# A fast-weight recurrence: state product with 128 moving columns, chunks of 16 rows, a state for each quarter

## What was changed

The chunk is now 16 rows, and after each chunk its part is added to the state: TensorE makes the part of 16 rows (`make_state`, in steps 8 to 15 and 16 to 47), ACT takes it from PSUM and GpSimd adds it to the other of two state buffers. The state product is done from step 16 on. Its moving operand is the states of two positions at once, 128 columns, so that half as many matmuls are issued, and the two halves of the accumulator are added to the row by two updates with a reciprocal masked by side (`rm`). The exponentials are masked by head by multiplying with a masked identity (`Ih`) on TensorE, and no longer by DVE. Keys and values keep two chunks in SBUF, and loads and stores are issued step by step instead of at the start.

```diff
-    SC, HC = 16, 32
-    NL = SL // SC
+    SC, NL = 16, 4
...
-    WS, EQ = 640, 16 * 34
-    MR, RT0, NR = 8, 14, 16
+    WS, EW, EQ = 640, 144, 2 * 144
+    PB, NB, NMK = 8, 4, 16
     with Stage(nc, "recur") as st:
-        K = [st.sb(f"K{a}", [CP, SL, FD]) for a in range(2)]
-        U = [st.sb(f"U{a}", [128, NL, 16, FD]) for a in range(2)]
+        K = [st.sb(f"K{a}", [CP, 2 * SC, FD]) for a in range(2)]
...
-        R = [st.sb(f"R{a}", [128, TG, FD]) for a in range(2)]
-        Ks = [st.sb(f"Ks{q}", [128, 2 * MR, FD]) for q in range(2)]
-        Us = [st.sb(f"Us{q}", [128, 2 * MR, FD]) for q in range(2)]
-        pr = st.sb("pr", [CP, HC, FD])
-        W = [st.sb(f"W{a}", [128, 2, WS]) for a in range(2)]
-        E = [st.sb(f"E{a}", [128, 4 * EQ]) for a in range(2)]
-        par2 = st.sb("par2", [128, 2])
+        R = [st.sb(f"R{q}", [128, 4, 32, FD]) for q in range(2)]
+        Ks = [st.sb(f"Ks{q}", [128, PB, 2, FD]) for q in range(2)]
+        Us = [st.sb(f"Us{q}", [128, PB, 2, FD]) for q in range(2)]
+        made = [st.sb(f"made{q}", [128, 2, 4, FD]) for q in range(2)]
+        pr = st.sb("pr", [CP, SC, FD])
+        W = [st.sb(f"W{a}", [128, WS]) for a in range(2)]
+        E = [st.sb(f"E{a}", [128, 8 * EW]) for a in range(2)]
+        Ih = st.sb("Ih", [128, 2, 128])
+        par16 = st.sb("par16", [128, 16])
...
-                    V.tensor_reduce(par[:], c.ident[:].rearrange("p (s k) -> p k s", k=k), AX.X, ALU.add).then_inc(s_own[0], 1)
+                V.tensor_reduce(par8[:], c.ident[:].rearrange("p (s k) -> p k s", k=8), AX.X, ALU.add).then_inc(s_own[0], 1)
+                V.tensor_reduce(par16[:], c.ident[:].rearrange("p (s k) -> p k s", k=16), AX.X, ALU.add).then_inc(s_own[0], 1)
                 dve.wait_ge(s_own[0], len(zeros) + 2)
+                V.tensor_reduce(side[:], par16[:].rearrange("p (w k) -> p w k", w=2), AX.X, ALU.add).then_inc(s_own[0], 1)
+                for h in range(2):
+                    V.tensor_copy(Ih[:, h, h::2], c.ident[:, h::2]).then_inc(s_own[0], 1)
+                dve.wait_ge(s_own[0], len(zeros) + 5)
...
+                    def store(k, a, z):
+                        t0, tg = GROUPS[a]
+                        r = slice(k * SC + 4 * z, k * SC + 4 * z + 4)
+                        for p in (slice(0, 112), slice(112, 2 * tg)):
+                            sp.dma_start(hs[i].rearrange("s t h d -> (t h) s d")[bass.ds(half * (2 * HT) + 2 * t0 + p.start, p.stop - p.start), r, :],
+                                         Hh[a][p, r, :]).then_inc(s_out, 16)
...
                     state_rows(1)
-                    load(sp, s_in[2], i, half, 2)
-                    load(sp, s_in[3], i, half, 3)
-                    store(0)
-                    state_rows(2)
-                    state_rows(3)
-                    store(1)
-                    store(2)
-                    if following:
-                        sp.wait_ge(s_out, 64 * 3)
-                        load(sp, s_pre, *following, 0)
-                    store(3)
+                    for k in range(NL):
+                        if k:
+                            for a in range(2):
+                                sp.wait_ge(s_mx[a], k * SC)
+                        if 1 <= k <= 2:
+                            state_rows(NB * k + 1)
+                        nxt = (s_in[k + 1], i, half, k + 1) if k + 1 < NL else (s_pre, *following, 0) if following else None
+                        for s in range(1, 13):
+                            sp.wait_ge(s_mx[0], k * SC + s)
+                            if nxt:
+                                if k == NL - 1 and s == 3:
+                                    sp.wait_ge(s_out, 16 * 2 * 16)
+                                for a in range(2):
+                                    if s <= 2:
+                                        load_keys(sp, *nxt, a, HALVES[s - 1])
+                                    elif s <= 4:
+                                        load_start(sp, *nxt, a, HALVES[s - 3])
+                                    else:
+                                        load_values(sp, *nxt, a, *divmod(s - 5, 2))
+                            if k and s >= 5:
+                                store(k - 1, *divmod(s - 5, 4))
+                            if k <= 2 and s in (4, 8):
+                                state_rows(NB * k + 1 + s // 4)
+                            if k <= 1 and s == 12:
+                                state_rows(NB * k + 4)
...
+                @block.gpsimd
+                def _(pool):
+                    P = nc.gpsimd
+
+                    for k in range(NL - 1):
+                        if k:
+                            pool.wait_ge(s_rk, NMK * k)
+                        for n in range(NMK):
+                            a, m = n % 2, 4 * (n // 2)
+                            old, new = (R[(k + z) % 2][:, 2 * a:2 * a + 2, m:m + 4, :] for z in range(2))
+                            pool.wait_ge(s_rc, 2 * (NMK * k + n + 1))
+                            if k:
+                                P.tensor_tensor(new, made[n % 2][:], old, ALU.add).then_inc(s_rk, 1)
+                            else:
+                                P.tensor_copy(new, made[n % 2][:]).then_inc(s_rk, 1)
 
...
                     def spread_exp(a, t):
-                        tg = GROUPS[a][1]
-                        act.wait_ge(s_et[a], t - HC + 1)
-                        nc.scalar.activation(E[a][:, 0:34 * TG].rearrange("p (m x) -> p m x", x=34)[:, 0:tg, 0:2],
-                                             eT[a][:, 0:2 * tg].rearrange("p (m h) -> p m h", h=2), ACT.Copy).then_inc(s_eg[a], 1)
+                        act.wait_ge(s_et[a], t - SC + 1)
+                        fours = E[a][:].rearrange("p (g y) -> p g y", y=EW)[:, :, 0:4 * 34].rearrange("p g (v y) -> p g v y", y=34)
+                        turned = eT[a][:, 0:128].rearrange("p (g w v h) -> p g w v h", w=2, v=4, h=2)
+                        for z in range(2):
+                            nc.scalar.activation(fours[:, :, :, 8 * z:8 * z + 2], turned[:, :, z], ACT.Copy).then_inc(s_eg[a], 1)
...
-                    def keep_state(n):
-                        a, m0, nm = positions(n)
+                    def take_state(n):
                         act.wait_ge(s_rm, n + 1)
-                        nc.scalar.activation(R[a][:, m0:m0 + nm, :], Rp[n % 2][:, 0:nm, :], ACT.Copy).then_inc(s_rc, 1)
+                        if n >= 2:
+                            act.wait_ge(s_rk, n - 1)
+                        for y in range(2):
+                            nc.scalar.activation(made[n % 2][:, y], Rp[y][:, 0:4, :], ACT.Copy).then_inc(s_rc, 1)
 
                     for t in range(SL):
...
                     def turn(a, t):
-                        n = t % HC + 1
+                        n = t % SC + 1
                         pe.wait_ge(s_dot[a], t + 1)
-                        for b in range((n - 1) // SC + 1):
-                            k = min(SC, n - SC * b)
-                            ins = nc.tensor.transpose(wT[a][0:8 * k, b, :], w[a][:, SC * b:SC * b + k, :].rearrange("p s k -> p (s k)"), c.ident[:])
-                        ins.then_inc(s_tr[a], 1)
+                        nc.tensor.transpose(wT[a][0:8 * n, 0:128], w[a][:, 0:n, :].rearrange("p s k -> p (s k)"), c.ident[:]).then_inc(s_tr[a], 1)
 
                     def turn_exp(a, t):
-                        pe.wait_ge(s_ed[a], t - HC + 1)
-                        nc.tensor.transpose(eT[a][:, 0:128], ed[a][:].rearrange("p h d -> p (h d)"), c.ident[:]).then_inc(s_et[a], 1)
+                        cp = 2 * GROUPS[a][1]
+                        pe.wait_ge(s_ex[a], t)
+                        for h in range(2):
+                            ins = nc.tensor.matmul(eT[a][64 * h:64 * h + 64, 0:128], e[a][0:cp, :], Ih[0:cp, h, :], start=True, stop=True)
+                        ins.then_inc(s_et[a], 1)
 
                     def state(a, t):
-                        if t == HC:
-                            pe.wait_ge(s_rc, NR)
-                        pe.wait_ge(s_eg[a], t - HC + 1)
-                        for j in range(16):
+                        rows = R[t // SC % 2][:].rearrange("p (a y) m d -> p a (y m) d", a=2)[:, a]
+                        if t % SC == 0:
+                            pe.wait_ge(s_rk, NMK * (t // SC))
+                        pe.wait_ge(s_eg[a], 2 * (t - SC + 1))
+                        for j in range(8):
+                            u, v = divmod(j, 4)
                             for q in range(4):
-                                m = 16 * q + j
-                                if m < GROUPS[a][1]:
-                                    nc.tensor.matmul(acc[a][32 * q:32 * q + 32, 0:FD], E[a][:, EQ * q + 32 * j:EQ * q + 32 * j + 32], R[a][:, m, :],
-                                                     start=(j == 0), stop=False)
-
-                    def recent(a, t, between=None):
-                        n = t % HC + 1
```

(134 more changed lines are left out.)

74 lines of the change are left out of this document (42 added, 32 removed).

## The program it belongs to

```python
def rec_step(carry, inp):
    R, h = carry
    zt, kt, vt, bt = inp
    qh = jax.nn.softmax(h, axis=-1)
    v_old = jnp.einsum('bhij,bhj->bhi', R, kt)
    R = R + (bt * (vt - v_old))[..., :, None] * kt[..., None, :]
    h = zt + jnp.einsum('bhij,bhj->bhi', R, qh)
    return ((R, h), h)
```

## Baseline

| what | value |
| --- | --- |
| time, median of 3 | 17905.24 us |
| the profiled execution: its time, its span | 17922.24 us, 17920.2 us |
| PE, DVE, ACT, POOL busy over the span | 12880.9, 10576.5, 6561.4, 2261.8 us |
| state product, L2881, x62976 | 1213.8 us busy |
| product with the values, L2894, x49152 | 1406.5 us busy |
| multiplication by the keys, L2945, x1024 | 1282.1 us busy |
| reduction to dots, L2950, x1024 | 1281.8 us busy |

### Profiler output for the unedited kernel

How to read it: one execution, slowest core, us unless ns; L and a number is a source line. 1 busy time by engine, 2 the same in 40 slices (tenths; PEclk the granted TensorE clock), 3 DMA queues, 4 the chain that set the end, 5 groups by cost and what they waited for, 6 DMA issues and landing times. The chain is left out here.

```text
span 17920.2 us, 593330 instructions
## 1 busy us (share of the span) xinstructions
PE 12880.9 (72%) x262069; PEld 10073.6 (56%) x262069; DVE 10576.5 (59%) x24424; ACT 6561.4 (37%) x16019; POOL 2261.8 (13%) x1394
## 2 busy tenths in 40 slices
PE   4607678871774999999999667666766776768787
PEld 3504566651543777777777455555555555655555
DVE  6451457774106666666666676677767673446785
ACT  3101236650212666666666211111121222226651
POOL 0038300003380111111111000000000000000001
PEclk9555568885876999999999678667866877878896
DMA  0313320021332111111111221112022207138872
GB/s 20 109 27 47 74 51 21 21 67 46 78 45 86 27 27 27 27 26 27 28 27 26 45 46 32 31 39 44 19 46 39 44 10 207 34 94 267 246 197 70
DMA packets 1835030, 1095.27 MB, mean 61 GB/s; under 512 B 1109166, under 2 KB 1763409, under 8 KB 1814481
## 3 DMA queue, kind: packets, MB, share of 16 engines
q1 hardware_dynamic: 1605063, 999.32, 23.1%
q0 software_dynamic: 227328, 57.19, 2.2%
HBM read 569.43 MB, written 484.53 MB: 59 GB/s over the span
## 5 line engine op out<-in xcount | busy, mean ns | idle before, releaser
L2894 PE MATMUL recur_acc<-recur_U,recur_W 8*32 8x64 f32 (+4 forms) x49152 | 1406.5, 271 | 514.1 <-ACT recur_W L2816 430.3
L2894 PEld LDWEIGHTS recur_acc<-recur_U,recur_W 8*32 8x32 f32 (+4 forms) x49152 | 1071.5, 140 | 931.5 <-ACT recur_W L2816 739.6
L2945 DVE TENSOR_TENSOR recur_pr<-recur_K,recur_e 124x64 f32<-124x64 f32 (+60 forms) x1024 | 1282.1, 1252 | 396.0 <-ACT recur_e L2828 395.7
L2881 PE MATMUL recur_acc<-recur_R,recur_E 128*32 128x64 f32 x62976 | 1213.8, 233 | 278.9 <-issue 268.2
L2950 DVE TENSOR_REDUCE recur_dot<-recur_pr 124x1 f32<-124x64 f32 (+60 forms) x1024 | 1281.8, 1252 | 29.7
L2881 PEld LDWEIGHTS recur_acc<-recur_R,recur_E 128*32 128x32 f32 x62976 | 1080.4, 119 | 378.0 <-issue 326.4
L2816 ACT ACTIVATE recur_W<-recur_wT 128x256 f32<-128x256 f32 (+16 forms) x1024 | 335.9, 328 | 2002.9 <-PE recur_wT L2866 2001.8
L2866 PE MATMUL recur_wT<-const_ident,recur_w 128*128 128x128 f32 (+15 forms) x1536 | 478.5, 374 | 763.9 <-DVE recur_w L2954 756.8
L2475 ACT ACTIVATE delta_B1l<-delta_pS 64x256 f32<-64x256 f32 x1968 | 745.2, 379 | 708.2 <-PE delta_pS L2375 683.5
L2475 ACT ACTIVATE delta_B0l<-delta_pS 64x256 f32<-64x256 f32 x1968 | 745.6, 379 | 620.4 <-PE delta_pS L2375 599.4
L2510 POOL TENSOR_TENSOR delta_QK<-delta_QK,delta_mx 128x512 f32<-128x512 f32 x369 | 380.3, 1045 | 3042.2 <-DVE delta_mx L2563 3042.2
(11 more groups left out here) (620 smaller groups left out, 33911.5 us busy)
## 6 DMA issues: line engine op xcount, KB each, us to landing
scr<-rel_BD SPq DMA_DIRECT2D x128, 1288.0 KB
rel_sc<-scr SPq DMA_DIRECT2D x128, 861.0 KB
xnT<-ln_xT SPq DMA_DIRECT2D x64, 492.0 KB, 3.0
kr<-delta_QK SPq DMA_DIRECT2D x492, 64.0 KB, 2.3
ur<-delta_Uf SPq DMA_DIRECT2D x492, 64.0 KB, 2.2
zz<-delta_Z SPq DMA_DIRECT2D x492, 64.0 KB, 2.2
recur_K<-kr SPq DMA_DIRECT2D x64, 448.0 KB
recur_H<-zz SPq DMA_DIRECT2D x64, 448.0 KB
```

Source lines behind the costliest of these rows:

```text
L2881: nc.tensor.matmul(acc[a][32 * q:32 * q + 32, 0:FD], E[a][:, EQ * q + 32 * j:EQ * q + 32 * j + 32], R[a][:, m, :], start=(j == 0), stop=False)
L2894: ins = nc.tensor.matmul(acc[a][32 * q:32 * q + 32, 0:FD], W[a][0:8 * k, b, 160 * q + 32 * j:160 * q + 32 * j + 32], U[a][0:8 * k, 2 * (t ...
L2945: V.tensor_tensor(pr[0:cp, 0:n, :], K[a][0:cp, r0:r0 + n, :], e[a][0:cp, None, :].to_broadcast([cp, n, FD]), ALU.mult).then_inc(s_own[a], 1)
```

## Measured

Faster: a run takes 6.9% less time than it did.

The kernel after takes 16,685.85 us, the median of 4 runs (16,676.53 to 16,692.02), against 17,908.75 us for the kernel before on the same chip (4 runs, 17,892.37 to 17,929.74). The ratio is 0.9315, with a 95% interval of 0.9304 to 0.9327. That is 1,223 us less, where about 700 had been forecast, and it lies outside the range given. The profiled execution after took 16,682.81 us, its span is 16,681.0 us.

A forecast was written before the change was run, and what follows sets the result against it. It took VectorE's long chunks and, in the third block, TensorE's state product as bounds. Blocks of 110, 145, 140, 128 plus 5 us make 528 against 605 per run, 640 less in eight: 17,250, with slack 17,200 us (16,850 to 17,550).

The forecast's parts named there:

- The long chunks were a bound: VectorE's chunks set the pace outside the third block; at most 16 rows cut its step from 9 to 11 us to 6 to 8.
- In steps 32 to 47 "TensorE sets it": Third block: TensorE bounds the step, its state product taking 2.20 us for 124 instructions, twice per step.
- The product with 128 columns takes 1.75 us instead of 2.20: State product on TensorE: 62 instructions with 128 columns stream what 124 with 64 do, saving 0.9 us per step.
- "The traces run a sixth above such ideal steps": Steps past the first block: real steps exceed TensorE's ideal 7.3 us with making, 6.3 without; blocks of 145, 140, 128 us.
- The making of states, about 1 us per step: TensorE, steps 16 to 47: 32 instructions, 1.97 us at half clock, about 1 us at full, in every step.
- TensorE gets the high clock in steps 16 to 31: Second block: TensorE should be busy enough there to be granted the high clock too.
- The first block, 110 us in the forecast for 100 before: Steps 0 to 15: 110 us, for the making of states, 32 matmuls per step in the last eight steps.
- The slower case: Clock stays at 0.50 through the state products: steps of 13 us, about 18,400 us; chance of slower 0.05.

## Afterwards

### Why the forecast was wrong

The forecast was 17,200 us (16,850 to 17,550); the kernel takes 16,685.9.

**The main cause.** Past step 15 a step of the kernel before took about the longer of two things, and the change shortened both where they bound. One was VectorE's chunk of up to 32 rows, which set the pace of steps 16 to 31. The other was the supply of instructions to TensorE, which set that of steps 32 to 47, and in steps 48 to 63 the two were about equal: TensorE stopped after whole blocks of 256 instructions and went on about 1.4 us after the next 16 KB packet of an instruction queue was in, one packet in some 3.75 us, so it got about 34 matmul instructions with their weight loads in a microsecond. In steps 32 to 47 it had 314 of them per step and in steps 48 to 63 it had 380, which is 9.2 and 11.1 us (9.4 and 11.4 measured); now it has 234 while states are made and 202 in the last 16 steps, 6.9 and 5.9 us (7.3 to 7.4 and 6.6 measured), and the state products begin 16 steps earlier at this price. With the 128-column matmuls split into two of 64 alone, the time went back to 17,931.9 us (17,908 before), and with VectorE's 16 extra rows put back alone to 17,606.3 us. So undoing the wide product gives back all of the 1,223 us, and undoing the short chunks 920 of them: the gain needs both. What it is worth that VectorE no longer masks the exponentials, and that loads are issued step by step, wasn't measured.

**The long chunks were a bound: right.** The forecast said that VectorE sets the pace at long chunks and that 16 rows take it away. With its extra rows back, the blocks of steps 16 to 31 and 48 to 63 took 171.7 and 179.1 us, against 116.1 and 121.4, and in the kernel before 177.6 and 191.1. VectorE is now busy for 5.6 and 5.2 us of a step there, less than the 6 to 8 forecast. For the last block it was half the story, as 380 matmul instructions at 34.1 per us need 11.1 us too; with the short chunks kept and the matmuls split that block still took 162.7 us.

**In steps 32 to 47 "TensorE sets it", by the 2.20 us of the state product: the wrong reason.** TensorE was the bound, but not by what it executes: it was busy for 118.9 of 149 us there. The forecast had no term for the supply of instructions. The trace was read where a step took 7.5 us and no stall fell, and the block averaged 9.4.

**The product with 128 columns takes 1.75 us instead of 2.20: mis-sized.** It takes 1.96 us, so it saves 0.5 us per step and not 0.9. The forecast took 15 ns for an instruction with 64 columns at full clock, half of the 30 ns measured at 0.50, where 18 were measured at full clock, and sized the wide product with it. That columns aren't the price was shown with the number of instructions held: with half the columns in 28 of 32 matmuls the time was 16,675.7 us, the same as after, and with VectorE's rows cut to 4 as well it was 16,573.4 us, against 16,618.9 with the rows cut and all the columns.

**"The traces run a sixth above such ideal steps": the step that failed.** The ideal steps were put at 7.3 us with the making of states and 6.3 without; 7.3 to 7.4 and 6.6 were measured. The forecast then added a tax, because the kernel before ran so far above its own ideal: 145, 140 and 128 us for the last three blocks, where 116.1, 118.4 and 121.4 were measured, the last with the 15.66 us between two runs. By its own ideal steps (117, 117 and 101 us) these are a fifth to over a quarter more, and not the sixth that it names; with a sixth it would have come to about 17,100 us, still over 400 too many. The excess in steps 32 to 47 went by the instruction count: they took 9.4 us each, the time in which 314 matmul instructions are supplied (9.2), and 7.5 only where no stop fell. It ended with it: the idle time before the state product that nothing in the profile releases ("issue") was 268.2 us and is at most 16.8 now, with the product in 48 steps of a run and not in 32.

**The making of states, about 1 us per step: mis-sized.** It takes 0.69 us at full clock.

**TensorE gets the high clock in steps 16 to 31: right.** The granted clock in them was 0.50 before, with TensorE waiting for VectorE, and 0.97 after, with TensorE busy for 113 of 116 us. The clock alone isn't the gain: with the matmuls split, it was mostly 0.83 to 1.00 in these steps too, and the block took 175.0 us, against 177.6 before at 0.50. What the steps of after would take at 0.50 no run shows.

**The first block, 110 us in the forecast for 100 before: 102.3 us measured,** against 94.1 before, so 8 us more where 10 were forecast. What the making and the loads spread over the steps each do there wasn't taken apart.

**The slower case,** a clock that stays at 0.50 for 18,400 us, didn't come. Its steps of 13 us in three blocks would by the forecast's own sum be about 19,000 us, and not 18,400.

### What to carry to other kernels

Where small matmuls run back to back and a program is unrolled, count instructions per microsecond over a whole block, and look for idle time that "issue" ends at equal distances; then, as here, the number of instructions is the price, and wider moving operands pay though they stream no less. Don't carry the gap between a kernel's ideal and its measured step over to a changed kernel before it has a name: find the lines that it consists of. And where two engines each fill a step, undo each part alone and both together, since the gains of the parts don't add.

### What the runs showed of the hardware beyond that

GpSimd's additions hold up some of VectorE's instructions and not others. The timeline of after at step 22:

```profile
11452.19 1.29 POOL L2859 TENSOR_TENSOR recur_R<-recur_made,recur_R 128x512 f32<-128x512 f32 x1 [5.58 <-ACT recur_made L2889]
11452.57 0.22 DVE L3027 TENSOR_REDUCE recur_mx<-recur_H 122x1 f32<-122x64 f32 x1
11452.71 0.84 DVE L3009 TENSOR_TENSOR recur_w<-recur_dot,recur_par 124x56 f32<-124x56 f32 x1
...
11455.83 0.20 DVE L3009 TENSOR_TENSOR recur_w<-recur_dot,recur_par 122x56 f32<-122x56 f32 x1
```

The weights of the dots (L3009) take 0.20 us alone and 0.84 us while GpSimd adds to the state, ending with it (11453.55 against 11453.48); the maximum (L3027), which has one input in SBUF, takes 0.22 us in the same time. The Trainium skill, on the page "SBUF — State Buffer", section "SBUF: two separate sides", says that VectorE's instructions with two SBUF inputs and GpSimd's share a pair of ports, held for a whole instruction; the trace agrees, with 0.64 us more once in a step. The turn that waits for these weights started at 11453.63 us, as the state product of the other group ended (11453.69), so in this step it cost next to nothing. No run took GpSimd's additions away, so their price isn't measured.

Two limits came out almost equal in the kernel after: 234 matmuls need 6.86 us at the rate of supply, and TensorE's work in such a step takes 6.85 us. That steps 16 to 47 now run near both is a coincidence of this size. Half the columns in 28 of 32 matmuls, with the count unchanged, gave 46 us; that fewer instructions alone would give as little is argued and wasn't run.
